# Attention block: the output projection as three fp32r products of split operands, with the residual in the token buffer

## The edit

The weights of the projection are split once into wp_h and wp_l, in the first step. Each tile of the attention output o is split just ahead of its projection: ScalarE copies it into o_h (fp32r) two slots ahead, GpSimd subtracts into o_l one slot ahead, in a ring of three tiles. The four fp32 products of a tile become twelve fp32r products, and the tensor engine waits for the split of its tile in place of the whole o. In the projection step the normalisation of the second half of o comes in slot 5 in place of 7, and its reciprocals are sent in slot 3 in place of 6. The residual is loaded into xs, the buffer of the next batch's tokens, with four tiles in place of three; raw Wv passes through prob and acc at the start, raw Wproj through xs. The program is also built with a smaller dynamic DMA scratch.

```diff
-RES = 3
+RES = 4
+SPLIT = 3
+EARLY_ROWS, EARLY_OUT = (12, 3), (15, 5)
+CAST_SLOTS = tuple(slot - 2 for slot in PROJ_SLOTS)
+SPLIT_SLOTS = tuple(slot - 1 for slot in PROJ_SLOTS)
 ...
+        self.proj = self.looped and k == 8
+        self.rows_slots = EARLY_ROWS if self.proj else ROWS_SLOTS
+        self.out_slots = EARLY_OUT if self.proj else OUT_SLOTS
 ...
-        wp = sb("wp", [P, CH, C])
+        wp_h = sb("wp_h", [P, CH, C], F32R)
+        wp_l = sb("wp_l", [P, CH, C], F32R)
 ...
+        o_h = sb("o_h", [P, SPLIT, NH // 2, P], F32R)
+        o_l = sb("o_l", [P, SPLIT, NH // 2, P], F32R)
-        res = sb("res", [P, RES, C])
+        res = xs
 ...
-            sp.wait_ge(w_lo, 2)
-            sp.dma_start(wp[:, :, :], Wproj.rearrange("(c p) n -> p c n", p=P)).then_inc(wp_in, 16)
+            sp.wait_ge(xt_done, 8)
+            sp.dma_start(xs[:, :, :], Wproj.rearrange("(c p) n -> p c n", p=P)).then_inc(wp_in, 16)
 ...
             def residual(s, t, b):
+                if t == 0:
+                    sp.wait_ge(xt_done, s.batches(TT, 16 if s.looped else 8))
 ...
# tensor engine
                 elif kind == "proj":
                     for c in range(CH):
-                        last = nc.tensor.matmul(w[:, :], o[:, c, a * P:(a + 1) * P], wp[:, c, :],
-                                                start=c == 0, stop=c == CH - 1)
+                        last = split_product(WB + bank, slice(0, 512),
+                                             [(o_h[:, a % SPLIT, c, :], wp_h[:, c, :]),
+                                              (o_h[:, a % SPLIT, c, :], wp_l[:, c, :]),
+                                              (o_l[:, a % SPLIT, c, :], wp_h[:, c, :])], c == 0, c == CH - 1)
 ...
-                        if kind == "proj" and a in (0, 4):
-                            pe.wait_ge(o_ready, s.heads(2, 0, -1 if a == 0 else 0))
+                        if kind == "proj":
+                            pe.wait_ge(w_lo, 3)
+                            pe.wait_ge(o_split, s.batches(TT, a + 1))
 ...
# the tail
-            pe.wait_ge(o_ready, 2 * NH * B)
             for t in range(TT):
                 bk, before = s.bank("proj", t)
-                entry("proj", t, 0, 4, bk, before, 0, nothing)
+                entry("proj", t, 0, 4, bk, before, 0, lambda: pe.wait_ge(o_split, s.batches(TT, t + 1)))
 ...
# ScalarE
+            def cast_out(s, t):
+                act.wait_ge(o_ready, s.heads(2, 0, t // 4 - 1))
+                if t >= SPLIT:
+                    act.wait_ge(proj_done, s.batches(TT, t - SPLIT + 1))
+                nc.scalar.copy(o_h[:, t % SPLIT, :, :], o[:, :, t * P:(t + 1) * P]).then_inc(o_hi, 1)
 ...
+                    if first and i == 3:
+                        act.wait_ge(wp_in, 16)
+                        nc.scalar.copy(wp_h[:, :, :], xs[:, :, :]).then_inc(w_hi, 1)
+                    if s.proj and i in CAST_SLOTS:
+                        cast_out(s, CAST_SLOTS.index(i))
 ...
# GpSimd
+            def split_out(s, t):
+                pool.wait_ge(o_hi, s.batches(TT, t + 1))
+                if t >= SPLIT:
+                    pool.wait_ge(proj_done, s.batches(TT, t - SPLIT + 1))
+                nc.gpsimd.tensor_tensor(o_l[:, t % SPLIT, :, :], o[:, :, t * P:(t + 1) * P],
+                                        o_h[:, t % SPLIT, :, :].bitcast(F32), ALU.subtract).then_inc(o_split, 1)
 ...
+                    if s.proj and i in SPLIT_SLOTS:
+                        split_out(s, SPLIT_SLOTS.index(i))
+                    if s.proj and i in PROJ_SLOTS:
+                        add_bias(s, PROJ_SLOTS.index(i))
 ...
             s = Step(pool, B - 1, "last", 8, plan, B, None)
+            for t in range(SPLIT):
+                split_out(s, t)
             normalise(s, -1, 1)
             for t in range(TT):
                 add_bias(s, t)
+                if t + SPLIT < TT:
+                    split_out(s, t + SPLIT)
```

More of the change, by code:

```diff
@@ L306, in attention_block @@
         o_ready = sem("o_ready")
+        o_hi = sem("o_hi")
+        o_split = sem("o_split")
         res_bias = sem("res_bias")
@@ L334, in tile_count, with wv_raw @@
             return s.batches(16 * len(range(r, TT, RES)), credit + 16 * (t // RES + 1))
+        def wv_raw(c):
+            return (prob if c < 2 else acc)[:, c % 2, :]
         def rows(h):
@@ L377, in _ @@
             for c in range(CH):
-                sp.dma_start(wp[:, c, :].rearrange("p (h d) -> p h d", h=NH),
+                sp.dma_start(wv_raw(c).rearrange("p (h d) -> p h d", h=NH),
                              Wv[:, c * P:(c + 1) * P, :].rearrange("h p d -> p h d")).then_inc(wv_in, 16)
             sp.dma_start(bias[:, :], bproj.partition_broadcast(P)).then_inc(bias_in, 16)
-            sp.wait_ge(w_lo, 2)
-            sp.dma_start(wp[:, :, :], Wproj.rearrange("(c p) n -> p c n", p=P)).then_inc(wp_in, 16)
+            sp.wait_ge(xt_done, 8)
+            sp.dma_start(xs[:, :, :], Wproj.rearrange("(c p) n -> p c n", p=P)).then_inc(wp_in, 16)
             def max_row(half, slot):
@@ L442, in step @@
                             twice(a, s.k % 2, s.heads(2, 2, a + 1))
-                    if i == ROWS_SLOTS[1] and not first:
+                    if i == s.rows_slots[1] and not first:
                         inv_to_rows(s, -1, 1)
@@ L446, in step @@
                         den_to_square(s, 0, 0)
-                    if i == ROWS_SLOTS[0]:
+                    if i == s.rows_slots[0]:
                         inv_to_rows(s, 0, 0)
@@ L451, in step @@
                         sp.wait_ge(xt_done, s.batches(8, 8))
+                        sp.wait_ge(w_lo, 3)
+                        for r in range(RES):
+                            sp.wait_ge(y_out[r], s.batches(16 * TT // RES, 16))
                         for t in range(4):
@@ L590, in _ @@
             pe.wait_ge(v_cols, 2)
-            pe.wait_ge(wp_in, 16)
             def other_work(s, i):
@@ L708, in _ @@
                     act.wait_ge(wv_in, 64)
-                    nc.scalar.copy(wv_h[:, :, :], wp[:, :, :]).then_inc(w_hi, 1)
+                    nc.scalar.copy(wv_h[:, 0:2, :], prob[:, :, :])
+                    nc.scalar.copy(wv_h[:, 2:4, :], acc[:, :, :]).then_inc(w_hi, 1)
                 if kind in ("xt", "qk", "qn", "v"):
@@ L712, in _ @@
                     take(kind, a, plan.place["start", 0, (kind, a)] % 2, int(qn), a + (3 if qn else 1))
+            act.wait_ge(w_lo, 2)
             for n in range(AHEAD):
@@ L762, in _ @@
             run(act, step)
+            s = Step(act, B - 1, "last", 8, plan, B, None)
+            for t in range(TT):
+                cast_out(s, t)
         @block.vector
@@ L860, in _ @@
                     dve.wait_ge(w_hi, 2)
-                    nc.vector.tensor_tensor(wv_l[:, :, :], wp[:, :, :], wv_h[:, :, :].bitcast(F32),
+                    nc.vector.tensor_tensor(wv_l[:, 0:2, :], prob[:, :, :], wv_h[:, 0:2, :].bitcast(F32), ALU.subtract)
+                    nc.vector.tensor_tensor(wv_l[:, 2:4, :], acc[:, :, :], wv_h[:, 2:4, :].bitcast(F32),
                                             ALU.subtract).then_inc(w_lo, 1)
@@ L943, in step @@
                             output(s, a, bk)
+                    if first and i == 6:
+                        dve.wait_ge(w_hi, 3)
+                        nc.vector.tensor_tensor(wp_l[:, :, :], xs[:, :, :], wp_h[:, :, :].bitcast(F32),
+                                                ALU.subtract).then_inc(w_lo, 1)
                     if i == INV_SLOTS[1] and not first:
@@ L1010, in normalise @@
                 if s.section == "body" and s.k == 8:
-                    pool.wait_ge(res_bias, s.batches(8, sum(p < OUT_SLOTS[tc] for p in PROJ_SLOTS)))
+                    pool.wait_ge(res_bias, s.batches(8, sum(p < s.out_slots[tc] for p in PROJ_SLOTS)))
+                    pool.wait_ge(o_split, s.batches(TT, sum(p < s.out_slots[tc] for p in SPLIT_SLOTS)))
+                if s.slots is None:
+                    pool.wait_ge(o_split, s.batches(TT, SPLIT))
                 end = s.h == 7 and not s.has_next
-                blocks = 0 if s.slots is None else min(OUT_SLOTS[tc] + 1 + AHEAD, BLOCKS if end else 99)
+                blocks = 0 if s.slots is None else min(s.out_slots[tc] + 1 + AHEAD, BLOCKS if end else 99)
                 pool.wait_ge(prob_l_pool, s.heads(per_pool, 0, sum(j % BLOCKS in POOL_BLOCKS for j in range(blocks))))
@@ L1030, in step @@
                         lo_part(j % 2, ring3(s, i + AHEAD), s.heads(BLOCKS, ahead, j + 1))
-                    if i == OUT_SLOTS[1] and not first:
+                    if i == s.out_slots[1] and not first:
                         normalise(s, -1, 1)
-                    if i == OUT_SLOTS[0]:
+                    if i == s.out_slots[0]:
                         normalise(s, 0, 0)
@@ L1057 @@
     from concourse.bass_utils import run_bass_kernel_spmd
-    nc = bacc.Bacc("TRN2", target_bir_lowering=False, num_devices=1)
```

(1 more changed line is left out.)

## The program it belongs to

```python
x = x + attn(group_norm(x, 32))
# attn, for B, C, H, W = 16, 512, 32, 32 and T = 1024:
xs = reshape(x, (B, T, C))
q, k, v = (einsum('btc,hcd->bhtd', xs, W) for W in (Wq, Wk, Wv))
att = softmax(einsum('bhtd,bhsd->bhts', q, k) / sqrt(64), axis=-1)
out = einsum('bhts,bhsd->bhtd', att, v)
out = reshape(transpose(out, (0, 2, 1, 3)), (B, T, 512)) @ Wproj + bproj
```

## Baseline

| | before |
|---|---|
| time, median of 3 runs | 4859.68 us (4859.32 to 4861.87) |
| profiled execution | 4860.69 us, span 4858.9 us |
| PE busy | 4610.2 us, 95% |
| ACT busy | 2864.6 us, 59% |
| DVE busy | 2775.0 us, 57% |
| POOL busy | 2319.6 us, 48% |
| granted PE clock, mean | 0.997 |

### Profiler output for the unedited kernel

The page is one execution under the profiler, slowest core; times in us unless marked ns, Lnnn a source line. Parts: engine busy times, 40 slices in busy tenths (PEclk is TensorE's granted clock), DMA queues, the critical chain, the costliest instruction groups (busy, mean ns, idle before and its releaser), DMA issues.

```text
span 4858.9 us, 72553 instructions
## 1 busy us (share of the span) xinstructions
PE 4610.2 (95%) x20352; PEld 3496.1 (72%) x20352; DVE 2775.0 (57%) x5284; ACT 2864.6 (59%) x5507; POOL 2319.6 (48%) x1837
## 2 busy tenths in 40 slices
PE   7999999999999999999999999999999999999998
PEld 5777777777777776767767677676776767767675
DVE  5655646556465564655656556465564656646454
ACT  4665746556465564655646566465664746647464
POOL 2444545445454454544545445454544545445455
PEclk9999999999999999999999999999999999999999
DMA  2111111111111111111111111211112111121101
GB/s 70 35 38 56 31 54 36 45 48 32 54 35 50 45 35 53 33 50 43 35 55 36 51 43 30 64 29 54 37 30 63 36 51 34 33 61 36 54 23 52
DMA packets 156933, 212.69 MB, mean 44 GB/s; under 512 B 56544, under 2 KB 57568, under 8 KB 156512
## 3 DMA queue, kind: packets, MB, share of 16 engines
q1 hardware_dynamic: 156512, 207.47, 15.4%
HBM read 105.12 MB, written 34.08 MB: 29 GB/s over the span
## 4 chain that ended last, share of the span: by engine, by line
issue 50%; POOL 42%; PE 6%; POOLq 1%; ACT 1%; DVE 1%; DMA 0%; SPq 0%; ACTq 0%; DVEq 0%
POOL prob_l L999 32%; POOL o L1016 6%; POOL res L1022 3%; PE bank L486 1%; PE bank L529 1%; POOL rstd L991 1%; POOLq L998 1%; PE bank L546 1%; PE bank L658 1%; PE bank L660 1%; PE bank L659 1%; PE bank L540 0%; PE bank L539 0%; POOLq L1015 0%; ACT prob_h L678 0%
## 5 line engine op out<-in xcount | busy, mean ns | idle before, releaser
L999 POOL TENSOR_TENSOR prob_l<-prob,prob_h 128x512 fp32r<-128x512 f32 x1408 | 1797.3, 1288 | 2389.4 <-ACT prob_h L678 2379.4
L678 ACT ACTIVATE prob<-bank 128x512 f32<-128x512 f32 x2048 | 1237.8, 604 | 1633.6 <-PE bank L540 1487.7
L832 DVE TENSOR_REDUCE smax<-bank 128x1 f32<-128x512 f32 x2048 | 1348.7, 684 | 954.8 <-PE bank L546 942.6
L678 ACT ACTIVATE prob_h<-bank 128x512 fp32r<-128x512 f32 x2048 | 1237.2, 604 | 194.3 <-PE bank L660 154.5
L658 PE MATMUL bank<-prob_h,vh 128*128 128x512 f32 x2048 | 832.6, 407 | 109.0 <-ACT acc L749 99.1
L546 PE MATMUL bank<-k_hl,q_hh 128*128 128x512 f32 x2048 | 798.9, 434 | 33.5 <-DVE smax L832 30.6
L539 PE MATMUL bank<-q_hh,k_hl 128*128 128x512 f32 x2048 | 822.6, 402 | 3.0 <-issue 2.1
L540 PE MATMUL bank<-q_lm,k_h 65*128 65x512 f32 x2048 | 812.3, 397 | 0.0
L659 PE MATMUL bank<-prob_h,vl 128*128 128x512 f32 x2048 | 808.0, 395 | 0.0
L660 PE MATMUL bank<-prob_l,vh 128*128 128x512 f32 x2048 | 807.9, 394 | 0.0
L771 DVE TENSOR_TENSOR prob_l<-prob,prob_h 128x512 fp32r<-128x512 f32 x640 | 507.4, 803 | 501.8 <-ACT prob_h L678 501.7
(11 more groups left out here) (58 smaller groups left out, 4360.1 us busy)
## 6 DMA issues: line engine op xcount, KB each, us to landing
xs<-in_x SPq DMA_DIRECT2D x128, 256.0 KB, 2.8
q_hh<-q_hh SPq DMA_DIRECT2D x256, 128.0 KB, 2.2
k_hl<-k_h SPq DMA_DIRECT2D x256, 128.0 KB, 2.4
inv_b<-inv_dram SPq DMA_DIRECT2D x256, 128.0 KB, 2.8
res<-in_x SPq DMA_DIRECT2D x128, 256.0 KB, 2.7
out_x<-res SPq DMA_DIRECT2D x128, 256.0 KB, 2.0
q_lm<-q_lm SPq DMA_DIRECT2D x256, 2.0 KB
den<-acc SPq DMA_DIRECT2D x256, 2.0 KB, 1.7
```

The source lines that it names most:

```text
L678: return nc.scalar.activation(out, ps[ST + bank][:, :], ACT.Exp, scale=SCALE)
L832: nc.vector.tensor_reduce(smax[:, j:j + 1], ps[SM + j % 2][:, :], AX.X, ALU.max).then_inc(rows_used, 1)
L999: nc.gpsimd.tensor_tensor(prob_l[:, r3, :], prob[:, ring2, :], prob_h[:, r3, :].bitcast(F32), ALU.subtract).then_inc(prob_l_pool, 1)
```

## Timing with the edit

New time over old: 1.0097, so slower.

| | before | after |
|---|---|---|
| time, median | 4859.5 us | 4907.2 us (4906.7 to 4908.1) |
| ratio after to before | | 1.0097 (95% interval 1.0080 to 1.0115) |
| profiled span | 4858.9 us | 4904.9 us |
| PE busy | 4610.2 us | 4571.5 us |
| POOL busy | 2319.6 us | 2485.3 us |

The tensor engine has less work than before, and the kernel takes 48 us longer. First the page of the changed kernel, the groups that answer to the earlier trace rows and the group that starts a projection tile (columns as there; the last column is the idle time just before the group, and what ended most of it).

A forecast was written before the change was run, and what follows sets the result against it. The prediction took the attention loop to be bound by the tensor engine, busy 95% of the span. Its terms, -84 + 60 - 15 - 11 = -50 us, gave 4810 us, in 8 of 10 cases between 4775 and 4845 us.

The forecast's parts named there:

- quicker products, 120 tiles in the loop: Loop projection tiles: twelve fp32r products take 2.73 us instead of 3.43, 0.70 us less a tile, 84 us for 120 tiles.
- waits for the splits, less old waits that go: Loop projection tiles: late splits add 60 us of tensor engine waits, while perhaps 15 us of accumulator bank waits go.
- tail: After the loop: two tiles run inside the 10 us wait for the last normalisation; with quicker products, about 11 us less.
- the count of 4 us of waits a batch: Loop: split waits of 2 us at tile 0, 0.6 at tile 3, 1.3 at tile 5; taken as 4 a batch.
- the 15 us of old waits: Loop: perhaps 15 us of tensor engine waits for accumulator banks were to go.
- the remark that there is no gap ahead of the projection tiles: Attention loop: where projection tiles run, the timeline shows no gap on the tensor engine before them.
- The gain of the products: Projection tiles: 0.70 us less for each of 128, 84 us in the loop and 6 us in the tail.
- The rival that was named: Loop: late splits delay low parts, all 120 tiles wait about 1.5 us, 180 us against 110; about 4930 us; slower: 0.04.

## Afterwards

### Why the prediction was wrong

The prediction was 4810 us, 50 us faster; measured were 4907 us, 48 us slower. **The main cause: the splits of the attention output were placed too late in GpSimd's order.** The tensor engine stood still ahead of three of eight projection tiles in every batch, 99.0 us in the loop against 20.2 us before, and its clock fell to 1.2 GHz 25 times in the loop instead of 3: 15 times behind the wait of tile 5, 10 times behind an old wait at the head of the step. With the same work, and the splits of tiles 0, 1, 2, 3 and 5 placed one or two slots earlier, the kernel took 4803.5 us.

Term by term, the loop and its two ends:

| step of the prediction | predicted | measured |
|---|---|---|
| quicker products, 120 tiles in the loop | -84 us | -77 us (0.64 us each: 3.43 to 2.79) |
| waits for the splits, less old waits that go | +60 - 15 | +79 us (99.0 - 20.2) |
| clock behind the waits | none | +35 us (22 more falls; 1.6 us each is an estimate) |
| a gap on PE behind the projection step | none | +10 us (waits named "issue", 12.5 against 2.1) |
| tail | -11 us | -6.5 us |
| start of the loop, without the wait of its tile 0 | none | +3.5 us |
| sum | -50 us | +44 us; the spans differ by 46.0 |

The price of a fall is an estimate from the tiles that saw one: 4.44 us against 2.88 with the quick products, 4.83 against 3.14 with the old ones.

- **The step that failed is the count of 4 us of waits a batch, together with the 15 us of old waits taken off it.** The loop had 79 us more of waits than before where the sum had 45. The waits came to 6.6 us a batch. At tile 0 the count gave 2 us and the trace shows 2.0 to 2.6. At tile 3 it gave 0.6 and 1.4 was measured, at tile 5 it gave 1.3 and 3.0 was measured. For tile 5 the prediction gives no row and no count, and what it left out is a late exponential. Tile 4 lies in the tensor engine's order ahead of the value products of slot 8, so the exponential that GpSimd waits for comes only after tile 4; then GpSimd does a low part, a bias, a low part and the split one after another, 5 us, while the tensor engine has just three short slots to fill that time. It came to tile 5 at 688.7 us and started it at 691.7. The same order stood in the trace of the kernel before, where GpSimd's idle stretch of 6.10 us at this place gives an estimate of 3.0 us for this wait.
- **The 15 us of old waits that were to go stayed.** Ahead of tile 5 the kernel before waited 1.2 us for its accumulator bank, although the prediction opens with the remark that there is no gap ahead of the projection tiles. In the changed kernel the longer wait for the split hides it; where the split of tile 5 came early, it was back at 1.3 us, since the bias addition that frees the bank still stood in GpSimd's queue.
- **The clock was missing from the sum altogether.** A tile that sees the lower level takes 4.4 us instead of 2.9. That the fall at tile 5 comes with the long wait, and doesn't need the quicker products, was shown from both sides: with the split of tile 5 alone moved, its wait fell from 3.0 to 1.4 us, no fall was left at that tile, and the kernel took 4854.0 us, 53 us less than the changed one; with the old fp32 products and the late splits the clock fell at tile 5 in 8 of 15 batches. Over all six kernels the clock fell at tile 5 in 23 of 30 batches with the wait of 3.0 us and in none of 60 with one of 1.3 to 1.4. The 7 more falls at the head, behind a wait that did not change, are not explained. The Trainium skill, on the page "TensorE: Matmul & The Clock Gate", section "HAM oscillation — how this bites in real kernels", tells of a loop whose every group of matmuls starts at the low clock after a wait for DMA of 3 to 5 us; the trace agrees in kind, with a wait of 2.85 us for another engine.
- **The gain of the products was nearly right.** It was read from a burst with a pace of 0.228 us a product; beside the value and score products they keep 0.233, so 2.79 us a tile and not 2.73. The Trainium skill, on the page "FP8 and Floating Point Precision", section "TensorE Precision Notes", has true fp32 take four passes through the array; here an fp32 product took 0.86 us and an fp32r product of the same width 0.233, and the ratio of 3.7 agrees roughly. With the products alone, and no split in the loop, the kernel took 4811.2 us.
- **The rival that was named had the right direction and nearly the right time, 4930 us, but partly by luck.** It let late splits delay GpSimd's low parts, so that all 120 tiles wait 1.5 us. It was three tiles in eight, 45 waits with 2.2 us each on average, plus the clock. And the low parts did not delay the tensor engine: its waits for those of GpSimd were 3.1 us in the whole kernel against 2.1 before. The splits were late behind the low parts, not the low parts behind the splits.
- **Not undone alone** were the other parts of the change, the residual in the token buffer, the earlier normalisation and the changed start. The table leaves them 3.5 us at the start of the loop and 2 us without a place.
- **The tail** did start 7 us earlier (3.1 us behind the last value product instead of 10.4), and gave part of this back, as its third tile waited 3.75 us for a bank, and its first, third and fourth tiles ran in part at the low clock.

### What to carry to other kernels

When work is given to an engine with time to spare, its share of busy time says little: what counts is where in its order the new piece stands, and what the engine must wait for ahead of it. Write down its queue around each piece from the timeline, from the last event that releases it to the moment at which the bottleneck needs the result, and put the piece ahead of the waits that it does not need. Then ask of each wait that remains whether the tensor engine's clock survives it: here a wait of 2.9 us ahead of one tile cost about 1.6 us more afterwards, and one of 1.3 us ahead of the same tile nothing. The length of a wait alone did not decide it, so look at each one in the trace.

### What the runs showed of the hardware

- **Waits under 3 us already cost clock, but not each time.** After a wait of 2.85 us and four products at 0.23 us, seven products in a row were paced at 0.43 us, at a granted clock of 0.50. Behind the old wait of 1.8 us at the head of each projection step the clock fell in some batches only: 3 of 15 in the kernel before, 10 in the changed one, 11 with the products alone, 5 with the splits earlier, and 4 each with tile 5 alone earlier and with the old products and the split work. The wait is the same length in all of them. A longer one, 2.0 to 2.6 us ahead of tile 0, had no fall behind it in any of 30 batches with the quick products and one in 15 with the old ones. So the length of a wait doesn't decide alone; what else does stays open.
- **A gap of 0.5 to 1.4 us on the tensor engine in 14 of the 15 batches, shortly after the last projection tile**, named "issue" (waiting for nothing that the profile shows), is there in every kernel with twelve fp32r products a tile (12.5 to 13.6 us in all). With the four fp32 ones 1.4 to 2.1 us in all are left of it. It isn't tied to the splits. Its cause was not tried.
- **A GpSimd subtraction of 128x512 takes 1.26 to 1.30 us** in the changed kernel, whether it makes prob_l or o_l, and ScalarE's copy of the same size 0.62 us; 128 more of each hardly changed the low parts (1291 against 1288 ns) and the exponentials (605 against 604).
